# A mixture-of-experts kernel: extra units get fixed experts and static weights, gate columns are selected for all gathered blocks at once, and the last outputs are reordered

## The diff under test

- An extra unit `x` now has an expert that is fixed when the program is built (`JOINS`): walking through the order of the pairs, each step brings in one expert. Its weights are read from `wall` in SBUF in place of a copy loaded from DRAM (28 loads of 129 KB and the DRAM table are gone). One word a unit holds the two block slots, so PE and DVE load one register a unit; PE has addresses that depend on registers in the first layer alone.
- The table of the extra units is built in one chain of small DVE instructions, two a turn from turn 1, in place of three steps at turns 1, 4 and 7.
- For gathered blocks the DVE no longer loads the pair's word: two matmuls (turns 2 and 3), two copies, two products and two sums make `gates` for all 27 blocks at once.
- SyncE fetches pair weights for the 64 blocks only.
- Outputs of blocks 52 to 61 are put one turn later, so that the root of the next batch comes ahead of them on POOL.

```diff
+
+
+def joining():
+
+    steps = []
+    for i, (one, two) in enumerate(zip(PAIRS, PAIRS[1:])):
+        expert, = set(two) - set(one)
+        steps.append((expert, max((b for b in range(i + 1) if expert in PAIRS[b]), default=-1)))
+    return steps
+
+
+JOINS = joining()
...
     for n in range(NT):
-        at = max(at + 0.8, NORM[n])
+        at = max(at + 0.8, NORM[n] + (QUICK <= n < NT - 2))
         turns.append(int(at))
...
-SLOTS_TURN, EXTRAS_TURN, TABLE_TURN = 1, 4, 7
+SLOTS_TURN = 1
+CHOICE_TURN = 2
...
-                elif a == E - 1:
-                    sp.dma_start(experts_d.rearrange("e p c -> p e c"), wall[:, :, :]).then_inc(pair_in, 16)
-
-            def fetch_weights(m, at):
-                reused(sp, h_sb, 2 * (m - DW + 1))
-                sp.dma_start(wb[m % DW][:, :, :], pairs_d[bass.ds(at & (E * E - 1), 1)]
-                             .rearrange("o p k c -> (o p) k c")).then_inc(wb_in[m % DW], 16)
-
-            def fetch_extras(m):
-                reused(sp, h_sb, 2 * (m - DW + 1))
-                for k in range(2):
-                    expert = extra_expert(sp, extra_word(sp, m, k))
-                    sp.dma_start(wb[m % DW][:, k, :], experts_d[bass.ds(expert, 1)]
-                                 .rearrange("o p c -> (o p) c")).then_inc(wb_in[m % DW], 16)
+
+            def fetch_weights(n, at):
+                if n >= DW:
+                    sp.wait_ge(h_sb, 2 * (turn_of(n - DW) + 1))
+                sp.dma_start(wb[n % DW][:, :, :], pairs_d[bass.ds(at & (E * E - 1), 1)]
+                             .rearrange("o p k c -> (o p) k c")).then_inc(wb_in[n % DW], 16)
 
             def fetch_rows(n, at):
                 sp.dma_start(row(n).bitcast(I32), rows_d[bass.ds(at >> 6, BLK), :]).then_inc(xs_in[n % DW], 16)
 
             sp.wait_ge(table, 1)
-            sp.wait_ge(pair_in, (2 * (E - 1) + 1) * 16)
+            sp.wait_ge(pair_in, 2 * (E - 1) * 16)
             for n in range(4):
                 fetch_weights(n, word(sp, n))
             sp.wait_ge(scattered, FIRST * PT * 16)
-            for m in range(MB):
-                if m == EARLY:
+            for n in range(NT):
+                if n == EARLY:
                     sp.wait_ge(table, 2)
                     sp.wait_ge(scattered_last, (NT - FIRST * PT) * 16)
-                if m == FULL:
+                if n == FULL:
                     sp.wait_ge(table, 3)
-                if extras(m):
-                    fetch_extras(m)
-                    continue
-                at = word(sp, slot(m))
-                if m >= 4:
-                    fetch_weights(m, at)
-                if m < FULL:
-                    fetch_rows(m, at)
+                at = word(sp, n)
+                if n >= 4:
+                    fetch_weights(n, at)
+                if n < FULL:
+                    fetch_rows(n, at)
             sp.wait_ge(y_out, NT * 16)
...
             def first_layer(m, columns):
                 v = m % 2
-                pe.wait_ge(wb_in[m % DW], wb_landed(m))
+                n = slot(m)
+                if n is not None:
+                    pe.wait_ge(wb_in[n % DW], n // DW * 16 + 16)
...
                 for k in range(2):
+                    w = wall[:, extra_expert(m, k), :] if n is None else wb[n % DW][:, k, :]
                     for b in range(HB):
-                        last = mm(ps_h[v][k][:, b * P:(b + 1) * P], wb[m % DW][:, k, b * P:(b + 1) * P], columns[k], start=True, stop=True)
+                        last = mm(ps_h[v][k][:, b * P:(b + 1) * P], w[:, b * P:(b + 1) * P], columns[k], start=True, stop=True)
                     last.then_inc(h_ps, 1)
...
                 if m == SLOTS_TURN:
                     pe.wait_ge(extra_sb, 1)
-                    mm(more[0:REST, 0:E], inbin[:, 2, :], member[:, :], start=True, stop=True)
-                    mm(more[0:REST, E:2 * E], inbin[:, 0, :], routing("step", NB)[:, 3 + E:3 + 2 * E], start=True, stop=True)
-                    mm(more[0:1, P:P + REST], routing("step", NB)[:, 2:3], inbin[:, 0, :], start=True, stop=True)
-                if m == EXTRAS_TURN:
-                    pe.wait_ge(extra_sb, 2)
-                    mm(more[0:REST, 0:1], routing("before", REST)[:, 0:REST], extra[:, 1, E - 1:E], start=True, stop=True)
-                if m == TABLE_TURN:
-                    pe.wait_ge(extra_sb, 3)
-                    mm(more[0:1, 0:NX], onesf[0:REST, 0:1], xcount[:, :], start=True, stop=True)
+                    mm(more[0:1, 0:2 * NX], bt[:, 11:12], routing("step", NB)[:, 3 + NB:3 + NB + 2 * NX], start=True, stop=True)
+                    mm(more[0:1, P:P + REST], routing("step", NB)[:, 2:3], begun[:, :], start=True, stop=True)
+                if CHOICE_TURN <= m < CHOICE_TURN + 2:
+                    pe.wait_ge(choice_sb, 1)
+                    mm(more[:, 0:REST * E], onesf[:, :], choice[:, m - CHOICE_TURN, :, :].rearrange("p j e -> p (j e)"),
+                       start=True, stop=True)
                 for k in range(2):
                     pe.wait_ge(h_sb, 2 * m + k + 1)
                     for b in range(HB):
-                        w = w2all[:, bass.ds(experts[k], 1), b, :].rearrange("p o d -> p (o d)")
+                        if extras(m):
+                            w = w2all[:, experts[k], b, :]
+                        else:
+                            w = w2all[:, bass.ds(experts[k], 1), b, :].rearrange("p o d -> p (o d)")
                         last = mm(ps_y[v][:, k * P:(k + 1) * P], hid[v][:, k, b, :], w, start=b == 0, stop=b == HB - 1)
                 last.then_inc(y_ps, 1)
 
...
+            slots_of = x1T[:, :].rearrange("p (s d) -> p s d", d=P)
             experts, columns = {}, {}
 
-            def look_up(m, k):
+            def look_up(m):
 
                 if extras(m):
-                    w = extra_word(pe, m, k)
-                    columns.setdefault(m, []).append(columns_of(extra_slot(pe, w)))
-                    experts.setdefault(m, []).append(extra_expert(pe, w))
+                    experts[m] = [extra_expert(m, k) for k in range(2)]
+                    columns[m] = [slots_of[:, FULL:, :][:, bass.ds(at, 1), :].rearrange("p o d -> p (o d)")
+                                  for at in extra_slots(pe, m)]
 
             turn(0)
             for m in range(MB):
@@ -706,10 +714,9 @@
                     experts[m] = [pe.snap(a & (E - 1), min_val=0, max_val=E - 1) for a in (at >> 3, at)]
                 if m + 1 == FULL:
                     pe.wait_ge(table, 3)
-                look_up(m + 1, 0)
+                look_up(m + 1)
                 if m:
                     second_layer(m - 1, experts.pop(m - 1))
-                look_up(m + 1, 1)
...
+                    w = wall[:, extra_expert(m, k), :] if n is None else wb[n % DW][:, k, :]
...
             def left_bins():
 
-                edges = routing("up", NB)
-                dve.tensor_scalar(pos, left, 0.0, None, ALU.is_gt)
-                dve.tensor_scalar(inbin[:, 0, :], edges[:, 0:REST], pre, None, ALU.is_ge)
-                tlink(dve.tensor_scalar(inbin[:, 1, :], edges[:, 0:REST], end, None, ALU.is_ge))
-                yield
-                dve.tensor_scalar(member[:, :], routing("step", NB)[:, 3:3 + E], pos, None, ALU.mult)
-                dve.scalar_tensor_tensor(out=inbin[:, 2, :], in0=edges[:, 1:REST + 1], scalar=pre, in1=inbin[:, 1, :],
-                                         op0=ALU.is_gt, op1=ALU.subtract).then_inc(extra_sb, 1)
-                yield
...
-            def extra_experts(more):
...
+                dve.tensor_scalar(begun[:, :], routing("up", NB)[:, 0:REST], pre, None, ALU.is_ge).then_inc(extra_sb, 1)
+                yield
+                dve.wait_ge(extra_sb, 1)
+                for k in range(2):
+                    at = 3 + NB + 2 * NX + k * E
+                    last = TT(choice[:, k, :, :], begun[:, :].unsqueeze(2).to_broadcast([NB, REST, E]),
+                              routing("step", NB)[:, at:at + E].unsqueeze(1).to_broadcast([NB, REST, E]), ALU.mult)
+                last.then_inc(choice_sb, 1)
+                yield
+
+            def one_hot(k):
+
+                more = ps_y[(CHOICE_TURN + k) % 2][:, 2 * P:4 * P]
+                dve.tensor_copy(chosen_of[:, k, :, :], more[:, 0:REST * E].rearrange("p (j e) -> p j e", e=E)).then_inc(one_hot_sb, 1)
+                yield
+
+            def gate_columns():
+
+                dve.wait_ge(xt_sb, FULL)
+                for k in range(2):
+                    dve.wait_ge(one_hot_sb, 2 + k)
+                    TT(chosen_of[:, k, :, :], chosen_of[:, k, :, :], pay[:, FULL:NT, G_AT:G_AT + E], ALU.mult).then_inc(one_hot_sb, 1)
+                    yield
+                for k in range(2):
+                    dve.wait_ge(one_hot_sb, 4)
+                    dve.reduce_sum(gates[:, k, :], chosen_of[:, k, :, :], AX).then_inc(gate_sb, 1)
+                    yield
+
+            def extra_table():
+
+
```

(177 more changed lines are left out.)

## The computation

```python
x = L0_attn_u                                   # (32, 256, 128)
x = layernorm(x + attn(x))                      # state recurrence by FFT, C_w, D
x = layernorm(x + ffn(x))

def ffn(hidden):                                # E = 8 experts, H = 256, top 2
    flat = hidden.reshape(T, 128)               # T = 8192 rows
    probs = softmax(flat @ router_w + router_b)
    topk_probs, topk_idx = top_k(probs, 2)
    weights = zeros_like(probs).at[rows, topk_idx].add(topk_probs)
    shared = gelu(flat @ sw1 + sb1) @ sw2 + sb2
    h1 = gelu(einsum('td,edh->teh', flat, rw1) + rb1)
    expert_out = einsum('teh,ehd->ted', h1, rw2) + rb2
    return shared + einsum('ted,te->td', expert_out, weights)
```

## Baseline

| | |
|---|---|
| time, median of 3 runs | 376.06 us (376.01 to 376.6) |
| the profiled execution: its own time, its span | 376.03 us, 374.2 us |
| busy: PE, DVE, ACT, POOL | 334.8, 255.6, 194.5, 213.9 us |
| share of the chain that ended last: PE, DVE, issue, POOL | 62%, 14%, 8%, 5% |
| 200 to 220 us: PE busy, its instructions, granted clock | 20.00 us, 180, 1.00 |
| 280 to 300 us: the same | 17.20 us, 121, 1.00 |
| 330 to 340 us: the same | 9.79 us, 86, 1.00 |

### Profiler output for the unedited kernel

How to read it: one execution, slowest core, us unless ns; L and a number is a source line. 1 busy time by engine, 2 the same in 40 slices (tenths; PEclk the granted TensorE clock), 3 DMA queues, 4 the chain that set the end, 5 groups by cost and what they waited for, 6 DMA issues and landing times.

```text
span 374.2 us, 9639 instructions
## 1 busy us (share of the span) xinstructions
PE 334.8 (89%) x2568; PEld 300.5 (80%) x2568; DVE 255.6 (68%) x998; ACT 194.5 (52%) x548; POOL 213.9 (57%) x235
## 2 busy tenths in 40 slices
PE   5899799999999999898799999999988899999910
PEld 3568678888888989787689999999877799999800
DVE  5988986989898999665556766566533236666640
ACT  2125366556464646564346777777544456556500
POOL 2011146576767676755564788787677702767780
PEclk9999999999999999999999999999999999999965
DMA  5949985121221111112789999996545546554110
GB/s 146 301 128 314 323 240 187 56 93 56 85 84 60 62 60 62 60 62 74 211 254 287 299 305 301 286 288 173 162 139 168 165 123 153 177 172 127 37 36 7
DMA packets 47366, 59.14 MB, mean 158 GB/s; under 512 B 6042, under 2 KB 35188, under 8 KB 47316
## 3 DMA queue, kind: packets, MB, share of 16 engines
q1 hardware_dynamic: 40532, 41.53, 38.5%
q0 software_dynamic: 6416, 16.88, 12.8%
q10 hardware_dynamic: 368, 0.13, 0.1%
HBM read 36.95 MB, written 21.56 MB: 156 GB/s over the span
## 4 chain that ended last, share of the span: by engine, by line
PE 62%; DVE 14%; issue 8%; POOL 5%; DVEq 4%; ACT 4%; DMA 1%; POOLq 0%; ACTq 0%
PE bank L681 13%; PE bank L657 12%; PE bank L571 7%; PE bank L558 5%; PE bank L572 3%; PE bank L503 3%; PE bank L488 3%; PE bank L504 3%; PE bank L489 3%; PE bank L528 3%; DVEq L349 2%; POOL rstdb L769 2%; POOL out_dram L773 2%; DVE pay L1333 2%; PE bank L515 1%
## 5 line engine op out<-in xcount | busy, mean ns | idle before, releaser
L882 ACT ACTIVATE hid<-bank,wb 128x128 f32<-128x128 f32 x312 | 89.0, 368 | 47.7 <-PE bank L657 44.0
L657 PE MATMUL bank<-x1T,wb 128*128 128x128 f32 (+1 forms) x624 | 83.9, 277 | 4.7 <-issue 4.3
L681 PE MATMUL bank<-w2all,hid 128*128 x624 | 85.2, 279 | 1.9 <-DVE pay L1333 0.8
L753 POOL DMA_INDIRECT slot_rows<-pay,sidx x64 | 67.8, 1059 | 32.1 <-issue 16.2
L657 PEld LDWEIGHTS bank<-x1T,wb 128*128 128x128 f32 x624 | 75.8, 192 | 7.5 <-issue 7.5
L681 PEld LDWEIGHTS bank<-w2all,hid 128*128 128x128 f32 x624 | 75.8, 192 | 5.9 <-issue 5.3
L773 POOL DMA_INDIRECT out_dram<-pay x64 | 63.5, 992 | 19.3 <-issue 13.0
L1327 DVE SCALAR_TENSOR_TENSOR pay<-bank,pay 128x128 f32<-128x128 f32 (+1 forms) x78 | 27.2, 348 | 42.6 <-PE bank L681 41.0
L744 POOL TENSOR_TENSOR rstd<-ve,half 128x4 f32<-128x4 f32 x16 | 17.6, 1098 | 62.3 <-DVE nm L999 62.3
L571 PE MATMUL bank<-s,hsb 128*128 128x128 f32 x256 | 41.1, 283 | 2.9 <-ACT hsb L835 2.3
L1333 DVE SCALAR_TENSOR_TENSOR pay<-bank,pay 128x128 f32<-128x128 f32 (+1 forms) x78 | 26.5, 339 | 19.5 <-issue 14.4
(11 more groups left out here) (200 smaller groups left out, 550.5 us busy)
## 6 DMA issues: line engine op xcount, KB each, us to landing
wb<-pair_weights SPq DMA_DIRECT2D x64, 258.0 KB
pay<-slot_rows SPq DMA_DIRECT2D x37, 136.0 KB
xg<-in_L_attn_u_dram SPq DMA_DIRECT2D x16, 256.0 KB, 4.0
wb<-expert_weights SPq DMA_DIRECT2D x28, 129.0 KB
pair_weights<-wall SPq DMA_DIRECT2D x2, 903.0 KB, 8.7
pair_weights<-wall SPq DMA_DIRECT2D x2, 774.0 KB, 10.4
pair_weights<-wall SPq DMA_DIRECT2D x2, 645.0 KB, 9.0
pair_weights<-wall SPq DMA_DIRECT2D x2, 516.0 KB, 7.8
```

The lines of the kernel that those rows point to most:

```text
L657: last = mm(ps_h[v][k][:, b * P:(b + 1) * P], wb[m % DW][:, k, b * P:(b + 1) * P], columns[k], start=True, stop=True)
L681: last = mm(ps_y[v][:, k * P:(k + 1) * P], hid[v][:, k, b, :], w, start=b == 0, stop=b == HB - 1)
L753: pool.indirect_dma_start(rows_d, bass.IndirectOffsetOnAxis(ap=sidx[:, t:t + 1], axis=0), row(t).bitcast(I32), None).then_inc(scattered if ...
L882: last = act.activation(hid[v][:, k, b, :], ps_h[v][k][:, b * P:(b + 1) * P], ACT.Gelu, bias=wb[m % DW][:, k, HID + b:HID + b + 1])
```

## A guess before measuring

TensorE was taken to bound the second stage. The sum 376.1 - 11 (extra units) - 2 (gathered blocks) + 0.5 (early cost), with 0 for the last outputs, gave 363.6 us; 363.3 us was said, range 360.5 to 367.5.

## Measured

Change in run time: -3.5%.

The changed kernel takes 363.21 us (median of 4 runs, 363.06 to 363.54) against 376.23 us (4 runs, 376.01 to 376.6) for the kernel before: a ratio of 0.9654, 95% interval 0.9639 to 0.967. The forecast was 363.3 us, from a sum of 363.6 us.

The account below looks back on a forecast made before the run.

Parts of the forecast that it names:

- The main cause of the outcome: In the 14 extra units on TensorE: less register work brings 2.61 us a unit to 1.8 to 1.9, 11 us off.
- the forecast's own bounds: In the second stage: the 14 extra units counted from 267.34 to 303.95 us, 36.6 us before the change.
- The rival: In the extra units: DRAM weight loads set the pace; putting them back would give 370 us or more; no chance given.
- The gathered blocks: In the 26 gathered blocks: gates as static columns shorten the DVE loop, 1.88 to 1.79 us each, 2 us off.
- The early cost: Early in the second stage: two wide matmuls, their copies and the longer table add about 0.5 us.
- The last outputs: At the end, on POOL: idle time goes, but POOL stays nearly full and deferred puts follow the last matmul; counted 0.
- with the root ahead that idle time goes: In the last outputs on POOL: putting the root first removes the 0.67 us wait for a normalisation after each root.

## Looking back

### Why the prediction was right

**The main cause of the outcome** is that TensorE had more register work (words loaded at run time, and matmul addresses made from them) in each of the 14 extra units than it could hide behind the matmuls, and the change takes more than half of it away. Its worth was put at 11 us and is 11.69 us: the stretch from the last full block to the first gathered block fell from 38.93 to 27.24 us (by the forecast's own bounds, which leave out the last full block, 11.23 us). Putting back two loaded words a unit and register addresses in both layers, on TensorE alone, with weights still in SBUF, took the time from 363.21 to 374.42 us and the stretch to 38.61 us, which leaves at most 0.3 us of it for the rest of the change. The rival, that the 28 weight loads from DRAM paced the units, fell: with those loads put back and the experts fixed the kernel took 362.93 us.

**Which register work.** The forecast named the loads and the addresses together. Apart, register addresses in both layers with one load cost 7.05 us (370.26 us), and a second load with addresses in one layer costs 2.1 us (365.33 us); together they cost 11.2 us, more than the sum of 9.2 us. Addresses in one layer beside one load are free, as the 1.79 us of the gathered blocks shows, and in both layers they are not. Why is open. A possible reading is that eight matmuls without such addresses can be handed to the engine ahead of time and cover the next register work; no run tested that.

**The gathered blocks** were to run at 1.79 instead of 1.88 us because the DVE would no longer load a register for each; forecast 2 us, measured 2.33 us. With the gates alone taken by a loaded word again the pace went back to 1.85 us and the time to 365.94 us. The rest of the way to 1.88 us is not explained by that run.

**The early cost** was put at 0.5 us and is 1.15 us, more than double, the term that was most off for its size. A third of a microsecond is there by the first block of the second stage (193.33 to 193.66 us), ahead of anything that the change adds to TensorE there. It can be scatter: in the changed kernel and the six made from it that moment lies between 193.12 and 193.83 us. The other 0.82 us come in the first ten turns of the stage, where two wide matmuls (0.63 us each) and two small ones stand in for five small ones: the two turns with a wide one take 2.6 us each, those behind them 1.9 us.

**The last outputs** were counted as 0, and the stretch from the last first layer to the end did stay (21.47 and 21.44 us). But that zero hides two things. The reordering of the outputs was expected to take away an idle time on GpSimd and to be neutral for the rest; with the outputs alone back in their old turns the kernel took 361.64 us against 363.21 us, and that stretch 20.14 us. So the rest of the change shortened the end by 1.3 us and the reordering took it back. The step that failed, inside a zero that held, is "with the root ahead that idle time goes": the 0.67 us waits do go, but GpSimd now idles 1.82 us once, waiting for the variance of the next batch while two finished blocks lie ready whose outputs come behind that root. The matmul pace did not need the reordering: it is 1.79 us either way once the gates are columns.

**The close hit is partly luck.** The sum came to 363.6 us and 363.3 us was said, with no reason for the last 0.3 us. The extra units, with the last full block, gave 0.7 us and the gathered blocks 0.3 us more than forecast, the early cost took 0.65 us back, and the zero for the end holds two effects of 1.3 us that cancel. The mechanism of the two large terms is shown; that the total came within 0.1 us is not owed to it.

### What to carry to other kernels

Count the register instructions between matmuls, not only the matmuls: a turn that loads two words and takes its addresses from registers in every group of matmuls cost half as much again here (2.61 against 1.79 us), and packing the words and fixing one operand when the program is built gave it all back. The fixed operand was the larger part: with it and two words a turn took 1.95 us, with one word and without it 2.34 us. Weight loads that were prefetched cost nothing here, so removing them was not the gain. When a bound moves, test again the parts of a change that were meant for the old one: here an output that was held back left its queue idle for 1.82 us.

### What was not expected of the hardware

Register instructions of nearly equal total length (1.03 and 1.06 us a unit) cost 0.55 us a unit as one load with addresses in both layers and 0.16 us as two loads with addresses in one; whether their place or their number (16 and 8) decides stays open. And holding each output back by one turn on GpSimd, the same work in another order, cost about 1.3 us on balance, although it removed the waits of 0.67 us behind each root.
